# Four gated attention and expert layers on 8 cores: second weights loaded early, expert rows turned on TensorE, last values in 4 products

## The chip, the cores and the metric

The kernel runs on all 8 cores of one Trainium2 chip (4 cores to a die). Each core takes an eighth of the batch, 8 sequences of 64 rows, with all weights; the cores don't talk to each other. The metric is the device time of the slowest core in microseconds, the median over runs.

## What is computed

Four layers, each an attention over a given context and then a mixture of experts, both added to x through a gate. Each core has x of 512 rows by 128 columns, in 4 tiles of 128 rows.

```python
x = x + tanh(g_xattn[0]) * L0_xattn(layernorm(x), ctx, ...)   # 16 heads
x = x + tanh(g_ffn[0])   * L0_ffn(layernorm(x), ...)          # 32 experts, top 6, one shared
x = x + tanh(g_xattn[1]) * L1_xattn(layernorm(x), ctx, ...)   # 16 heads
x = x + tanh(g_ffn[1])   * L1_ffn(layernorm(x), ...)          # 8 experts, top 2, shared
x = x + tanh(g_xattn[2]) * L2_xattn(layernorm(x), ctx, ...)   # 8 heads
x = x + tanh(g_ffn[2])   * L2_ffn(layernorm(x), ...)          # 8 experts, top 2, shared
x = x + tanh(g_xattn[3]) * L3_xattn(ctx, layernorm(x), mask, ...)  # 2 heads
x = x + tanh(g_ffn[3])   * L3_ffn(layernorm(x), ...)

def L3_xattn(x, latents, mask, ...):          # keys and values of the context and of the rows themselves
    kv = concatenate([layernorm(x) @ Wkv.T, ln @ Wlkv.T], axis=1)
    q, k, v = heads(ln @ Wq.T), heads(kv[:, :128]), heads(kv[:, 128:])
    attn = softmax(where(mask_and_ones, rmsnorm(q) @ rmsnorm(k), -big))
    return (attn @ v) @ Wo.T + bo

def L3_ffn(h, ...):                            # 4 experts of 256 hidden columns, top 2
    hid = relu(layernorm(h @ w1[e]) * ln_g[e] + ln_b[e])
    return layernorm(sum_of_top2(gate * (hid @ w2[e])))
```

## The kernel before

**Stages.** The phases are A0, F0, A1, F1, A2, F2, A3, F3 (attention and experts of the four layers). The 4 tiles go in two groups g of 2 tiles (256 rows), so there are 16 stages such as A3.0 and A3.1, and the attention of one group runs beside the experts of the other. Every engine has one hand-written order of the steps of all stages (the tables TENSOR_ORDER, SCALAR_ORDER, VECTOR_ORDER, POOL_ORDER): each word names a program and takes its steps up to the next `yield`. The engines meet only at semaphores, so the order of a table sets what an engine is held up by.

**Gated experts (F0 to F2).** An expert is a chunk of 128 hidden columns: TensorE makes two products of 128x256 (L1701, L1702), ScalarE a tanh (L1774), VectorE two products (L1823, L1830), PoolE the scaling with the expert's weight (L1810), TensorE the products down to the rows (L1727), all of a group added up in one PSUM bank. Six times, once a group and layer, a product of a tile of zeros (L1724) opens that bank before the first of them. The expert weights of F0 and F1 go through DRAM: SP stores `cw_rows` to `c_scratch` and loads it back spread over all partitions (`spread_weights`). SP issues every load of the kernel in one order: first the inputs and the weights of F0, then, as soon as TensorE has turned the last layer's keys (`k3T_psum`), the rows of F0.0 and the weights of F1 in three pieces, later those of F2 and F3.

**Context.** Keys and values of the four layers are made in the first 40 us. In the last layer the values of the context are eight products (L1324) into the lower 64 rows of two PSUM banks, four tiles by two sequences; ScalarE copies them at L1343. The rows' own values are made in A3.0 and A3.1 at L1391, two products a tile, both into the upper 64 rows, and ScalarE copies them at L1505.

**Last experts (F3).** The gains and biases of the hidden norm come as columns (`cols`). During F2 the kernel prepares them: PoolE multiplies the identity with the gains (L2314), TensorE's two products of 128x512 with ones (L2053) give the gains on every partition, VectorE multiplies w1 with them (`w1g`, L2298), and TensorE turns the biases (L2059), which ScalarE copies at L2075. `w1g` is used at L2196 and the biases at L2181, both in the last group. L2140 and L2144 are the forms and the router's logits of F3.

**Start.** VectorE clears `vd_small` (L2577) and the padding of the context tiles and weights (L2567, L2570), makes the statistics of the context and of the first rows, and one of two spread products of the first keys (L881), the other by PoolE. PoolE makes the identity (L2506) and the diagonal tile (L2520 to L2529). TensorE multiplies the identity with itself 14 times (L805) while it waits. The first scores are L912.

Of the kernel before, what the change touches and what calls it, by code (L numbers as in the profile page):

```python
# [7 lines left out]
F32 = mybir.dt.float32  # L8
# [53 lines left out]
keysA0*2 A0.0 keysA0 A0.0 keysA2 A0.0 keysA1 A0.0 keysA1 keysA2*2 A0.0 keysA2 A0.0*2 keysA2 A0.0 keysA3 keysA2*3  # L62
frontF0.0 A0.1 frontF0.0 keysA3 A0.1 upF0.0*2 keysA3 upF0.0 frontF0.0 A0.1 downF0.0 upF0.0*3 A0.1 upF0.0 A0.1 upF0.0*2
A0.1 upF0.0 A0.1 upF0.0 downF0.0 A0.1 upF0.0*2 downF0.0*5 upF0.0 downF0.0 frontF0.1 upF0.0 frontF0.1 upF0.0 downF0.0
upF0.0 downF0.0*2 upF0.1 downF0.0*4 upF0.1 downF0.0*2 upF0.1 frontF0.1 upF0.1*2 A1.0 downF0.1 A1.0 upF0.1 A1.0
upF0.1*2 A1.0 upF0.1*2 A1.0 upF0.1 downF0.1 A1.0 upF0.1 downF0.1 A1.0 upF0.1 A1.0 downF0.1*2 A1.0*2 upF0.1 A1.0
downF0.1*3 A1.0 upF0.1 downF0.1 upF0.1 downF0.1*2 frontF1.0 upF0.1 frontF1.0 downF0.1 upF1.0 downF0.1*5 upF1.0*4 A1.1
upF1.0 frontF1.0 A1.1 upF1.0 A1.1 upF1.0 downF1.0 upF1.0 downF1.0 A1.1 upF1.0 A1.1 upF1.0 downF1.0 A1.1 upF1.0
downF1.0*2 A1.1 upF1.0 A1.1 upF1.0 A1.1*2 upF1.0 A1.1 upF1.0 downF1.0*2 A1.1 downF1.0*3 upF1.0 downF1.0 upF1.0
frontF1.1 downF1.0*2 frontF1.1 downF1.0 upF1.1 downF1.0*4 upF1.1*2 frontF1.1 upF1.1 downF1.1*2 A2.0 upF1.1 A2.0*2  # L70
upF1.1 A2.0*2 upF1.1 downF1.1 upF1.1*2 A2.0 downF1.1*2 A2.0 upF1.1 A2.0 upF1.1 A2.0 upF1.1*2 A2.0 upF1.1 downF1.1
A2.0*2 downF1.1 upF1.1 A2.0 upF1.1 downF1.1 upF1.1*2 downF1.1 frontF2.0 downF1.1*2 frontF2.0 downF1.1*7 upF2.0
frontF2.0*2 upF2.0*2 A2.1 downF2.0 A2.1 frontF2.0 A2.1 upF2.0 A2.1*2 upF2.0 frontF2.0 upF2.0 downF2.0 frontF2.0 A2.1
downF2.0*2 upF2.0 prepare A2.1*2 upF2.0 A2.1*2 prepare upF2.0 A2.1*2 downF2.0*2 A2.1 downF2.0*3 prepare frontF2.1*2
prepare A3.0 upF2.1 A3.0 prepare A3.0 frontF2.1 prepare frontF2.1 upF2.1*2 downF2.1 upF2.1 A3.0 frontF2.1 A3.0*2
# [476 lines left out]
def sync_program(nc, sp, K):  # L552
    A = K.A

    def load(dst, name, sem):
        sp.dma_start(dst, A[name]).then_inc(sem, 16)

    def load_experts(p):

        J, n = CHUNKS[p], PIECES[p]  # L560
        for i in range(n):
# [2200 lines left out]
```

## Time and profile before

| | us |
|---|---|
| median of 3 runs | 260.37 (260.27 to 261.13) |
| span of the profiled execution, core 7 | 259.1 |
| spans of the other cores | 256.9 to 259.0 |
| TensorE busy | 241.4 |
| VectorE, ScalarE, PoolE busy | 194.0, 106.9, 106.3 |

The time of a run is taken around the span on the slowest core. A product in float32 shows as two records. Of a group of records the views give the start and the busy time; the slot, from its start to the start of the next group, is what the group holds TensorE for, as the records overlap.

### The profile page before, as it was taken

The numbers are of one execution on the slowest core, as the hardware profiler recorded it, in microseconds if no ns is written. First come the engines' busy times: TensorE is split into PE (matmuls) and PEld (weight loads), VectorE is DVE, ScalarE is ACT, GpSimd is POOL, SyncE is SP. The second block draws the span as 40 slices with busy tenths as digits, with TensorE's granted clock in tenths as the row PEclk, the third lists the DMA queues.
The fourth block names the chain that finished last, engine by engine and source line by source line (L and its number), as shares of the span: only waits on it lengthen the run. The fifth ranks groups of instructions, "written<-read, shape, count | busy, mean of one in ns | idle before, by whom it ended". The sixth has DMA issues, their size and how long they took to land.

```text
span 259.1 us, 5579 instructions; the slowest of 8 cores (256.9 to 259.1 us)
## 1 busy us (share of the span) xinstructions
PE 241.4 (93%) x2000; PEld 195.2 (75%) x2000; DVE 194.0 (75%) x684; ACT 106.9 (41%) x246; POOL 106.3 (41%) x163
## 2 busy tenths in 40 slices
PE   7889999999999999999999999999999998798891
PEld 7536766899759998688988888888975786476571
DVE  7793689978889568985797987756668679655865
ACT  2366753613136323454213543244515651476050
POOL 2536304784208845076421664570026614601511
PEclk9999999999999999999999999999999999689997
DMA  6996002998049000159105000000000000000001
GB/s 143 260 347 204 4 0 49 228 296 311 0 119 210 5 0 1 39 151 376 38 2 138 27 3 0 4 0 3 3 0 1 1 3 0 1 3 0 1 13 30
DMA packets 6667, 19.51 MB, mean 75 GB/s; under 512 B 1664, under 2 KB 2608, under 8 KB 6256
## 3 DMA queue, kind: packets, MB, share of 16 engines
q1 hardware_dynamic: 6640, 19.16, 25.4%
q8 instruction: 16, 0.26, 0.4%
q14 instruction: 11, 0.09, 0.1%
HBM read 18.81 MB, written 0.34 MB: 74 GB/s over the span
## 4 chain that ended last, share of the span: by engine, by line
PE 78%; DVE 11%; ACT 5%; issue 4%; POOL 1%; POOLq 0%; DVEq 0%
PE ps L1701 14%; PE ps L1727 14%; PE ps L1702 12%; PE ps L929 3%; PE ps L912 3%; PE ps L752 3%; PE ps L920 3%; PE ps L1142 1%; PE ps L2100 1%; PE ps L2196 1%; PE ps L2218 1%; PE ps L1391 1%; PE ps L2110 1%; PE ps L1389 1%; PE ps L1113 1%
## 5 line engine op out<-in xcount | busy, mean ns | idle before, releaser
L1810 POOL TENSOR_TENSOR work<-work 128x256 f32<-128x256 f32 x64 | 45.5, 732 | 50.5 <-DMA work<-c_scratch 25.7
L1774 ACT ACTIVATE work<-ps 128x256 f32<-128x256 f32 x88 | 33.1, 383 | 60.6 <-PE ps L1702 60.5
L1823 DVE SCALAR_TENSOR_TENSOR work<-work,ps 128x256 f32<-128x256 f32 x88 | 36.5, 415 | 18.0 <-ACT work L1774 17.7
L1727 PE MATMUL ps<-raw,work 128*128 128x128 f32 x352 | 47.6, 276 | 0.0
L1727 PEld LDWEIGHTS ps<-raw,work 128*128 128x128 f32 x352 | 44.9, 192 | 2.0 <-POOL work L1810 0.3
L1701 PE MATMUL ps<-yT_expert,raw 128*128 128x256 f32 x144 | 45.0, 394 | 0.8 <-ACT vd L1343 0.6
L1702 PE MATMUL ps<-yT_expert,raw 128*128 128x256 f32 x144 | 42.8, 379 | 0.0
L1830 DVE SCALAR_TENSOR_TENSOR work<-work,ps 128x256 f32<-128x256 f32 x88 | 36.6, 416 | 1.8
L1702 PEld LDWEIGHTS ps<-yT_expert,raw 128*128 128x128 f32 x144 | 27.4, 190 | 3.7
L1701 PEld LDWEIGHTS ps<-yT_expert,raw 128*128 128x128 f32 x144 | 22.9, 190 | 7.8 <-DVE work L1830 4.5
L684 POOL TENSOR_TENSOR raw<-raw,minus_half 128x2 f32<-128x2 f32 (+3 forms) x11 | 8.8, 802 | 31.6 <-DVE raw L716 20.3
L881 POOL TENSOR_TENSOR attn<-kT,diag 128x512 f32<-128x512 f32 x14 | 14.3, 1044 | 12.5 <-PE ps L912 10.7
L684 POOL TENSOR_TENSOR expert_rstd<-expert_rstd,minus_half 128x2 f32<-128x2 f32 x6 | 4.2, 702 | 22.5 <-DVE expert_rstd L671 22.5
L684 POOL TENSOR_TENSOR attention_rstd<-attention_rstd,minus_half 128x2 f32<-128x2 f32 x8 | 5.6, 700 | 15.1 <-DVE attention_rstd L671 15.1
L992 ACT ACTIVATE attn<-ps 128x1024 f32<-128x1024 f32 x8 | 8.2, 1026 | 7.9 <-PE ps L920 7.9
L1788 POOL TENSOR_TENSOR ys<-expert_yt,cw 128x256 f32<-128x256 f32 x14 | 8.8, 650 | 4.8 <-DVE cw L1989 3.6
L1701 PE MATMUL ps<-work,raw 128*128 128x256 f32 x32 | 10.1, 398 | 0.1
L929 PEld LDWEIGHTS ps<-vd_small,attn 128*64 128x64 f32 x256 | 8.1, 138 | 2.6 <-issue 1.5
L1035 DVE TENSOR_REDUCE attn<-ps 128x16 f32<-128x1024 f32 x8 | 9.7, 1216 | 0.0
L1702 PE MATMUL ps<-work,raw 128*128 128x256 f32 x32 | 9.5, 379 | 0.0
L912 PE MATMUL ps<-attn 64*64 64x512 f32 x64 | 8.7, 614 | 0.8 <-DVE attn L881 0.8
L929 PE MATMUL ps<-vd_small,attn 128*64 128x18 f32 x256 | 8.9, 212 | 0.4 <-ACT attn L992 0.3
(287 smaller groups left out, 445.5 us busy)
## 6 DMA issues: line engine op xcount, KB each, us to landing
work<-c_scratch SPq DMA_DIRECT2D x24, 256.0 KB, 6.4
raw<-in_experts SPq DMA_DIRECT2D x3, 1152.0 KB, 14.9
raw<-in_experts SPq DMA_DIRECT2D x4, 768.0 KB, 10.1
raw<-in_experts SPq DMA_DIRECT2D x2, 960.0 KB, 11.5
w_x<-in_w_x SPq DMA_DIRECT2D x1, 896.0 KB, 17.7
w_c<-in_w_c SPq DMA_DIRECT2D x1, 576.0 KB, 6.7
raw<-in_experts_up SPq DMA_DIRECT2D x1, 512.0 KB, 8.3
raw<-in_experts_down SPq DMA_DIRECT2D x1, 512.0 KB, 10.4
```

What stands on the lines that cost most here:

```text
L684: pool.tensor_tensor(out, source, K.minus_half[:, 0:source.shape[1]], ALU.pow).then_inc(ready, 1)
L881: return engine.tensor_tensor(K.v[p].kbd[i][:, y, :, :], K.kT[p][:, t, y, :].unsqueeze(1).to_broadcast([P, HP, SEQ]), K.diag[:, :].unsquee ...
L912: last = mm(bank[banks[x]][half(y), :], V.q[half(x), i * P + y * SEQ:i * P + (y + 1) * SEQ], kbd[half(x), y, :], start=True, stop=True)
L929: last = mm(bank[O_SMALL[i]][half(y), j * n:(j + 1) * n], V.pT[i][:, j, half(y)], K.vd[p][:, TG * g + i, y, j, :], start=True, stop=True)
L1035: dve.tensor_reduce(mx, scores_of(i), axis=AX.X, op=ALU.max).then_inc(steps.sem, steps.one())
L1701: mm(bank[:, 0:GC], weight(K, p, j, 0), moving, start=True, stop=True)
L1702: mm(bank[:, GC:2 * GC], weight(K, p, j, 1), moving, start=True, stop=True).then_inc(K.gu_psum.sem, 1)
L1727: last = nc.tensor.matmul(d_bank[:, i * P:(i + 1) * P], prod[:, i * P:(i + 1) * P], weight(K, p, j, 2), start=False, stop=j == J - 1 and i ...
L1774: act.activation(V.th[n % 3], K.bank[up_bank(p, g, j)][:, 0:GC], ACT.Tanh, scale=0.5).then_inc(K.th_ready.sem, 1)
L1810: pool.tensor_tensor(prod, prod, V.c[:, r, :], ALU.mult).then_inc(K.hid_made.sem, 1)
L1823: dve.scalar_tensor_tensor(out=V.gate[n % 2], in0=V.th[n % 3], scalar=1.0, in1=bank[:, 0:GC], op0=ALU.add, op1=ALU.mult).then_inc(K.gate_m ...
L1830: dve.scalar_tensor_tensor(out=V.prod[n % PRODS], in0=V.gate[n % 2], scalar=0.5, in1=bank[:, GC:2 * GC], op0=ALU.mult, op1=ALU.mult).then_ ...
```

## The change

- **Rows of the last experts.** One transpose on TensorE (16 columns of `cols`) and a copy by ScalarE make rows of the gains and biases; SP stores them to DRAM once, loads the gains back onto all partitions and the biases onto four, when F1 has ended. PoolE multiplies them with w1 in one product of 128x1024. L2053, L2059, L2314, L2298, L2075 and three memsets go.
- **Last values.** L1324 becomes four products of 128 rows in one bank, copied in two halves; the masks and keys are laid out to match. At L1391 the two products of a tile go to different halves of the rows, and ScalarE copies them in two pieces each.
- **Second weights.** Pieces 2 and 3 of F1's weights are issued as soon as the rows are stored, piece 1 when `k3T_psum` comes, ahead of the rows of F0.0.
- **Zero products** (L1724) and their tile go; the first product of a group opens the bank.
- **Memsets.** `vd_small` is cleared on PoolE; VectorE pads `w_c` first. The first wait of F0's chunks on the values is one per bank.
- **Warming.** Two identity products fewer at the start (12), four new ones (`warming`) in F3.0 and A3.1.
- **Four new order tables.**

In the last attention's first group (A3.0), TensorE's queue before, from the first product of ones, and after, from the transposes of the same rows:

```order
305 L2053 MATMUL ps<-raw 128x512
306 L752 MATMUL ps<-ident,attention_yt 128x128 x2
307 L1701 MATMUL ps<-yT_expert,raw 128x256
308 L1702 MATMUL ps<-yT_expert,raw 128x256
309 L1389 MATMUL ps<-w_x,yT_attention 128x256
310 L1391 MATMUL ps<-w_x,yT_attention 64x128 x2
311 L2053 MATMUL ps<-raw 128x512
312 L1389 MATMUL ps<-w_x,yT_attention 128x256
313 L1391 MATMUL ps<-w_x,yT_attention 64x128 x2
314 L752 MATMUL ps<-ident,ys 128x128 x2
315 L2059 MATMUL ps<-ident,raw 128x128 x2
316 L752 MATMUL ps<-ident,ys 128x128 x4
```

```order
298 L756 MATMUL ps<-ident,attention_yt 128x128 x2
299 L1718 MATMUL ps<-yT_expert,raw 128x256
300 L1719 MATMUL ps<-yT_expert,raw 128x256
301 L1402 MATMUL ps<-w_x,yT_attention 128x256
302 L1404 MATMUL ps<-w_x,yT_attention 64x128 x2
303 L756 MATMUL ps<-ident,ys 128x128 x2
304 L1402 MATMUL ps<-w_x,yT_attention 128x256
305 L1404 MATMUL ps<-w_x,yT_attention 64x128 x2
306 L756 MATMUL ps<-ident,ys 128x128 x4
```

L1389 and L1391 are now L1402 and L1404. The products of ones and the transposes of the biases are gone, and the chunk L1718, L1719 stands where L1701, L1702 stood.

At the end of the last gated experts, TensorE's queue before and after; `forms` and `router` belong to F3.0, `attention_yt` and `w_x` to A3.1:

```order
355 L2140 MATMUL ps<-forms,yT_expert 128x512 x2
356 L2144 MATMUL ps<-router,yT_expert 128x4 x2
357 L752 MATMUL ps<-ident,attention_yt 128x128 x2
358 L1389 MATMUL ps<-w_x,yT_attention 128x256
359 L1391 MATMUL ps<-w_x,yT_attention 64x128 x2
360 L1389 MATMUL ps<-w_x,yT_attention 128x256
```

```order
342 L2142 MATMUL ps<-forms,yT_expert 128x512 x2
343 L1392 MATMUL ps<-ident 128x128 x2
344 L2146 MATMUL ps<-router,yT_expert 128x4 x2
345 L756 MATMUL ps<-ident,attention_yt 128x128 x2
346 L1392 MATMUL ps<-ident 128x128 x2
347 L1402 MATMUL ps<-w_x,yT_attention 128x256
348 L1404 MATMUL ps<-w_x,yT_attention 64x128 x2
```

Two of the new identity products (L1392) stand ahead of the logits, two behind the transposes.

At the start, VectorE's queue before (its first rows, then those ahead of its first spread product) and after:

```order
1 L2577 MEMSET vd_small 128x2304
2 L2567 MEMSET w_first_c 32x256
3 L2567 MEMSET cT_first 32x512
4 L2549 BN_STATS cstats<-ctx 128x6 x4
```

```order
12 L2570 MEMSET ctxT 32x512
13 L2570 MEMSET cT_last 32x512
14 L2570 MEMSET w_c 32x1536
15 L2571 MEMSET zeros 128x128
16 L660 BN_STATS attention_stats<-X 128x6 x2
17 L881 TENSOR_TENSOR attn<-kT,diag 128x512
```

```order
1 L2555 MEMSET w_first_c 32x256
2 L2555 MEMSET cT_first 32x512
3 L2555 MEMSET w_c 32x1536
4 L2537 BN_STATS cstats<-ctx 128x6 x4
```

```order
16 L680 TENSOR_SCALAR attention_yt<-X,attention_mv,attention_rstd 128x128 x2
17 L2557 MEMSET ctxT 32x512
18 L2559 MEMSET cT_last 32x512
19 L886 TENSOR_TENSOR attn<-kT,diag 128x512 x2
```

The large memset has left VectorE, and the one of `w_c` stands in its place.

```diff
+downF2.1 A3.0*2 upF2.1 A3.0 upF2.1 downF2.1*6 F3.0*3 warming*2 F3.0 A3.1 warming*2 A3.1*2 F3.0*4 A3.1 F3.0 A3.1*2

 def sync_program
+    sp.wait_ge(K.affine_rows_made, 1)
+    sp.dma_start(K.affine_scratch.rearrange("x q p -> (x q) p"), K.affine_rows[:, :]).then_inc(K.affine_stored, 16)
+    load_experts(F1, first=1)
+    sp.wait_ge(K.k3T_psum, 1)
+    load_experts(F1, last=1)
     spread_weights(nc, sp, K, F0, 0)
-    sp.wait_ge(K.k3T_psum, 1)
-    load_experts(F1)
     spread_weights(nc, sp, K, F0, 1)
...
+    sp.wait_ge(K.affine_stored, 16)
+    sp.wait_ge(K.down_done.sem, K.down_done.ended(F1, 1))
+    sp.dma_start(K.w1g.rearrange("p e h -> p (e h)"),
+                 K.affine_scratch[0].rearrange("q p -> (q p)").unsqueeze(0).to_broadcast([P, Q3 * P]))\
+        .then_inc(K.gains_loaded, 16)
+    sp.dma_start(K.v[F3].bT[0:P:P // E3, :], K.affine_scratch[1].rearrange("(e c) p -> e (c p)", e=E3))\
+        .then_inc(K.biases_loaded, 16)

 def small_context_tensor
-        for _ in range(14):
+        for _ in range(12):

 def l3_context_tensor
     for t in range(TILES):
-        for y in range(2):
-            n = (2 * t + y) % 4
-            last = mm(K.bank[V3_BANKS[t // 2]][half(0), n * D:(n + 1) * D], c[:, t * P + y * SEQ:t * P + (y + 1) * SEQ],
-                      W["vc"], start=True, stop=True)
+        last = mm(K.bank[V3_BANK][:, t * D:(t + 1) * D], c[:, t * P:(t + 1) * P], W["vc"], start=True, stop=True)

+def warming_tensor(nc, pe, K):
+    for i in range(4):
+        yield
+        if i == 0:
+            attention_banks_free(pe, K, A3, 1)
+        nc.tensor.matmul(K.bank[CB][:, 0:P], K.ident[:, :], K.ident[:, :], start=True, stop=True)

 def l3_tensor
         for y in range(2):
-            last = mm(b[half(1), (2 + y) * D:(3 + y) * D], ...
+            last = mm(b[half(1 - y), (2 + y) * D:(3 + y) * D], ...

 def l3_scalar
-        act.activation(K.vd[A3][half(1), TG * g + i, :, :, 0:DH2],
-                       bank[QKV_L3[i]][half(1), 2 * D:4 * D]..., ACT.Copy)
+        for y in range(2):
+            last = act.activation(K.vd[A3][half(1 - y), TG * g + i, y, :, 0:DH2],
+                                  bank[QKV_L3[i]][half(1 - y), (2 + y) * D:(3 + y) * D]..., ACT.Copy)

 def experts_up_tensor
-        if p == F0 and g == 0 and j == 0:
-            pe.wait_ge(K.v2_ready, TILES)
-            pe.wait_ge(K.v3_ready, 1)
+        if (p, g) == (F0, 0) and j < len(UP_BANKS):
+            if UP_BANKS[j] == V3_BANK:
+                pe.wait_ge(K.v3_ready, 1)
+            else:
+                pe.wait_ge(K.v2_ready, max(t for t in range(TILES) if V2_BANKS[t] == UP_BANKS[j]) + 1)

 def experts_down_tensor
-        if j == 0:
-            nc.tensor.matmul(d_bank[:, 0:GC], K.zeros[:, 0:P], K.zeros[:, :], start=True, stop=False)
...
-                                    start=False, stop=j == J - 1 and i == TG - 1)
+                                    start=j == 0 and i == 0, stop=j == J - 1, skip_group_check=True)

 def l3_prepare_tensor
+    nc.tensor.transpose(bank[0:2 * Q3, 0:P], K.cols[:, at:at + 2 * Q3], K.ident[:, :]).then_inc(K.affine_psum, 1)
...
-        nc.tensor.matmul(bank, K.ones, K.gain_rows.rearrange("p q d -> p (q d)"), start=True, stop=True)\
-            .then_inc(K.gains_psum, 1)
-    for c in range(2):
-        last = nc.tensor.transpose(bank[:, c * P:(c + 1) * P], K.bpad[:, c, :], K.ident[:, :])

 def l3_prepare_pool
-        pool.tensor_tensor(K.gain_rows, K.ident[:, :].unsqueeze(1).to_broadcast([P, 4, P]), ...
+    pool.wait_ge(K.gains_loaded, 16)
+    pool.wait_ge(K.w3_steps, 3)
+    pool.tensor_tensor(K.w1g, K.w1g, K.w1, ALU.mult).then_inc(K.w1g_made, 1)

 def constants_pool
+    yield
+    pool.memset(K.vd_small[:, :, :], 0.0).then_inc(K.cleared, 1)

 def padded_vector
-    for tile in (K.w_first_c, K.cT[A0]):
+    for tile in (K.w_first_c, K.cT[A0], K.w_c):
```

## Rows read from the trace of the kernel before

**Rows 1.** The page, part 1 and the clock slices of part 2.

```profile
PE 241.4 (93%) x2000; PEld 195.2 (75%) x2000; DVE 194.0 (75%) x684; ACT 106.9 (41%) x246; POOL 106.3 (41%) x163
PEclk9999999999999999999999999999999999689997
```

**Rows 2.** Windows of core 7: length, PE busy (records), clock, DMA share, GB/s.

```profile
32.00:192.00 160.00, 158.48 (x1383) 1.00 0.28 81
192.00:200.00 8.00, 6.92 (x35) 1.00 0.00 1
200.00:218.00 18.00, 17.51 (x132) 1.00 0.01 1
...
222.00:224.00 2.00, 2.00 (x8) 0.59 0.00 0
```

**Rows 3.** The cores view, cores 0 and 7.

```profile
core 0: 257.3 us, clock 0.997
...
core 7: 259.1 us, clock 0.982
```

**Rows 4.** Timeline, core 7, PE, 220 us: start, length, line, what, [idle before].

```profile
220.29 0.41 PE L752 MATMUL ps<-ident,attention_yt 128*128 128x128 f32 x2 [0.91 <-DVE attention_yt L676]
...
221.36 0.70 PE L1389 MATMUL ps<-w_x,yT_attention 128*128 128x256 f32 x2 [0.66 <-ACT yT_attention L762]
```

**Rows 5.** The same timeline, PE, 32 to 40.

```profile
32.15 1.96 PE L1324 MATMUL ps<-w_c,cT_last 128*64 128x128 f32 x16
34.03 0.70 PE L953 MATMUL ps<-yT_attention,w_first 128*128 128x256 f32 x2
35.30 0.67 PE L1701 MATMUL ps<-yT_expert,raw 128*128 128x256 f32 x2 [0.57 <-ACT vd L1343]
...
39.83 0.28 PE L1724 MATMUL ps<-zeros 128*128 128x256 bf16 x1
39.95 0.61 PE L1727 MATMUL ps<-raw,work 128*128 128x128 f32 x4
```

**Rows 6.** The same timeline, PE, 195 to 200.

```profile
195.56 0.65 PE L1391 MATMUL ps<-w_x,yT_attention 128*64 128x128 f32 x4
196.15 1.12 PE L2053 MATMUL ps<-raw 128*128 128x512 f32 x2
197.11 0.59 PE L1389 MATMUL ps<-w_x,yT_attention 128*128 128x256 f32 x2
...
198.49 0.38 PE L2059 MATMUL ps<-ident,raw 128*128 128x128 f32 x2
199.44 0.63 PE L752 MATMUL ps<-ident,ys 128*128 128x128 f32 x4 [0.56 <-ACT raw L2075]
```

**Rows 7.** The same timeline, all engines, the start.

```profile
1.35 1.98 DVE L2577 MEMSET vd_small<- 128x2304 f32 x1 [1.35 <-PEq L2755]
...
11.51 2.04 POOL L881 TENSOR_TENSOR attn<-kT,diag 128x512 f32<-128x512 f32 x2 [1.74 <-ACT kT L846]
...
14.25 1.09 PE L912 MATMUL ps<-attn 64*64 64x512 f32 x8 [0.75 <-DVE attn L881]
```

**Rows 8.** Groups by shape: busy us, mean ns of one; idle before, releaser.

```profile
L1113 PE MATMUL ps<-w_c,ctxT 128*64 128x256 f32 x32 | 3.9, 385 | 0.0
...
L1505 ACT ACTIVATE vd<-ps 64x256 f32<-64x256 f32 x4 | 1.4, 376 | 0.1
```

**Rows 9.** The line view of VectorE's L881: ns min/median/max.

```profile
L881 DVE TENSOR_TENSOR attn<-kT,diag x2: 657/1052/1448, 12.7 to 14.9; 128x512 f32<-128x512 f32 x2
```

**Rows 10.** Timeline of SP, PoolE and PE, 39 to 52, and the DMA issues.

```profile
39.51 1.17 SPq L609 DMA_DIRECT2D c_scratch<-cw_rows  x2
...
48.06 2.80 POOL L1810 TENSOR_TENSOR work<-work 128x256 f32<-128x256 f32 x4 [1.04 <-DMA work<-c_scratch]
...
51.52 0.61 PE L1727 MATMUL ps<-raw,work 128*128 128x128 f32 x4
...
raw<-in_experts SPq DMA_DIRECT2D x3, 1152.0 KB, 14.9
```

More of the change, by code:

```diff
@@ L67 @@
[L67 to L71, printed above, removed]
@@ L519, in carve @@
         K.std = V.take(b, TG, P)
-        early = Views()
-        early.at[id(b)] = (V.at[id(b)] - 2 * GC - TG * P - E3 * HID3 - E3 * GC)
-        K.gain_rows, K.bpad, K.ones = early.take(b, 4, P), early.take(b, 2, P), early.take(b, P)
         V.mixed, V.onorm = V.take(b, GROUPS, TG, D), V.take(b, GROUPS, TG, D)
@@ L556, in load, with load_experts @@
         sp.dma_start(dst, A[name]).then_inc(sem, 16)
-    def load_experts(p):
+    def load_experts(p, first=0, last=None):
         J, n = CHUNKS[p], PIECES[p]
-        for i in range(n):
+        for i in range(n)[first:last]:
             lo, hi = (x * J // n * 3 * P for x in (i, i + 1))
@@ L1366, in l3_context_vector @@
     dve.wait_ge(K.fill, FILLED)
-    dve.tensor_scalar(K.mb[:, :, 0:SEQ], K.mask, 1.0, MASKED, ALU.subtract, ALU.mult).then_inc(K.maskbias, 1)
+    for y in range(2):
+        last = dve.tensor_scalar(K.mb[half(y), :, half(y)], K.mask[half(y)], 1.0, MASKED, ALU.subtract, ALU.mult)
+    last.then_inc(K.maskbias, 1)
 def l3_context_pool(nc, pool, K):
@@ L1399, in scores @@
                 last = mm(bank[S_L3[i][h]][half(y), 0:KEYS3], V.q[half(h), i * P + y * SEQ:i * P + (y + 1) * SEQ],
[L1400 removed]
+                          K.k3[half(h), t, 2 * y:2 * y + 2, :].rearrange("p c k -> p (c k)"), start=True, stop=True)
         last.then_inc(K.s_psum.sem, 1)
@@ L1504, in l3_scalar @@
         yield
-        act.activation(K.vd[A3][half(1), TG * g + i, :, :, 0:DH2],
-                       bank[QKV_L3[i]][half(1), 2 * D:4 * D].rearrange("p (y h d) -> p y h d", y=2, h=2), ACT.Copy)\
-            .then_inc(K.vlat_ready.sem, 1)
+        for y in range(2):
+            last = act.activation(K.vd[A3][half(1 - y), TG * g + i, y, :, 0:DH2],
+                                  bank[QKV_L3[i]][half(1 - y), (2 + y) * D:(3 + y) * D].rearrange("p (h d) -> p h d", h=2),
+                                  ACT.Copy)
+        last.then_inc(K.vlat_ready.sem, 1)
     yield
@@ L2565, in padded_vector @@
     yield
-    for tile in (K.w_first_c, K.cT[A0]):
+    for tile in (K.w_first_c, K.cT[A0], K.w_c):
         dve.memset(tile[DC:P, :], 0.0).then_inc(K.padded, 1)
     yield
-    for tile in (K.cT[A1], K.cT[A3], K.w_c):
-        dve.memset(tile[DC:P, :], 0.0).then_inc(K.padded, 1)
-    dve.memset(K.zeros[:, :], 0.0).then_inc(K.padded, 1)
+    dve.memset(K.cT[A1][DC:P, :], 0.0).then_inc(K.padded, 1)
+    yield
+    dve.memset(K.cT[A3][DC:P, :], 0.0).then_inc(K.padded, 1)
 def values_cleared_vector(nc, dve, K):
-    yield
-    dve.memset(K.vd_small[:, :, :], 0.0).then_inc(K.cleared, 1)
     yield
```

188 lines of the change are left out of this document (80 added, 108 removed).

## The prediction, made blind

> **What bounds the kernel now.** I read four views. The page's first parts come first: TensorE (PE) is busy for 93% of the span, and its granted clock stands at full in every slice but three [rows 1]. The windows view says where the other 7% is: of the 160 us from 32 to 192 only 1.5 us are idle, from 192 to 200 1.1 us of 8 [rows 2]. So from 32 to about 217 us PE is the bound, and a PE product that goes away there is worth its slot (the time from its start to the start of the next one), as long as no chain of other engines takes over. Before 32 us and after 217 us it is not the bound. The cores view shows the last piece: core 7 takes 259.1 us, core 0 257.3 us, and core 7 has the lower mean clock, 0.982 against 0.997 [rows 3].  The windows put the loss at one place: core 7's granted clock is 0.59 from 222 to 224 us [rows 2], which is the lower level (1.2 GHz) for most of that stretch. Before it fell PE waited twice, 0.91 us for the rows of the last attention (L752) and 0.66 us for their transpose (L1389) [rows 4]. The metric is the slowest core, so this loss is in it. The profiled span is 259.1 us; the median of the runs is 260.37 us, so 1.3 us lie around the span. I take changes off 260.4.
>
> **The change, part by part.**
>
> *Clock.* Four PE products that compute nothing for the result (two go ahead of L2144, two behind the transposes of L752, where rows 4 show PE waiting) are 0.22 us each by the slot of a 128x128 product, 0.88 us in all. The waits of 0.91 and 0.66 us cover them: cost 0, and 0.9 us if no wait were there. If the clock then stays up on every core, the slowest core is like core 0: 259.1 - 257.3 = **1.8 us** gained; if not, 0. I take 1.8, as over half of the idle time ahead of the fall is filled, and core 0 shows that the stretch can be passed without a fall.
>
> *Zero products (L1724).* Six go, one per group of the three gated layers. One slot is 39.83 to 39.95, 0.11 us [rows 5]. 6 x 0.11 = **0.66 us**, all in the dense part.
>
> *Values of the last context (L1324).* Eight products into 64 rows, 16 records, take 32.15 to 34.03 = 1.89 us [rows 5]. Four into 128 rows have 8 records of the same 0.12 us: 0.94 us less. Behind them PE waited 0.57 us at L1701 for ScalarE's copy L1343 [rows 5]; after the change the first chunks wait for other banks only, which may give that back too, and the two copies of ScalarE that replace one read half as many columns each. I take **0.95 us**, bounds 0.5 and 1.5.
>
> *Rows of the last experts.* The second of two products L2053 holds PE from 196.15 to 197.11, 0.96 us, and the first is its like; the two transposes L2059 start at 198.49, and with the wait for ScalarE's copy L2075 behind them (0.56 us) the next group starts at 199.44, 0.95 us [rows 6]. All three go: 0.96 + 0.96 + 0.95 = 2.87 us. What replaces them is one transpose near 16 us (0.11 us), two loads, and one PoolE product of 128x1024. PoolE's price for that is not in the trace; it lies between twice and four times its 128x512 product (1.02 us each, two of them in 2.04 us [rows 7]), 2 to 4 us. Only the last group of the last experts needs it, behind the whole last attention, and PoolE is busy 41% of the span [rows 1], so I cost it at nothing; without that cover it would be all of the 2 to 4 us. The memsets and the copy that VectorE loses are worth nothing there either, since VectorE isn't last.
>
> *Values of the last attention (L1391).* They keep their number, but the two of a tile now go to different halves of the PSUM rows. The nearest row for two halves side by side is L1113: 32 records of 256 columns in 3.9 us, 0.12 us each [rows 8], where a record that wide takes 0.22 us alone. L1391's group of four takes 195.56 to 196.15, 0.59 us [rows 6]; half of it is 0.29 us. Two groups lie in the dense part: 0.59 us. The other two lie in the last attention's chain, 0.3 to 0.6 us, but ScalarE now copies these values in four pieces of half the columns where it had two of 376 ns (L1505, [rows 8]), between steps that the experts wait for: between nothing and 0.75 us more. I set that pair at 0, bounds -0.4 and +0.4.
>
> *How much of it counts.* The zero products and L1324 lie where PE waits for nothing: 0.66 + 0.95 = 1.6 us in full. The other 2.87 + 0.59 = 3.5 us lie between 192 and 200 us, where PE already idles 1.1 us of 8 [rows 2] and the last attention's chain (normalise, project, square, power, transpose) runs beside it. Removing filler exposes that chain; a new order can pull later products forward, as PE is busy for 17.5 of the 18 us behind it [rows 2]. With neither proof I take half, **1.7 us**, ends 0 and 3.5.
>
> *Start.* VectorE's memset of vd_small (1.98 us from 1.35) goes to PoolE, and the padding of w_c goes ahead of the context's statistics, so VectorE is free when the first keys come. PE's first scores (L912) start at 14.25 [rows 7], when VectorE's spread product is ready; that product took 1448 ns beside PoolE's and 657 ns alone [rows 9]. PoolE's start at 11.51 says when the keys were there. Started then, VectorE's product and PoolE's first one are done by 12.5 to 13.2: 1.0 to 1.7 us earlier. Against this a 128x512 product (0.9 us, as L2053) that stood ahead of L912 now stands behind it. And PoolE now makes the diagonal tile ahead of the identity, so PE's first products start about 1.1 us later; two of them fewer give most of it back. Net **0.4 us**, bounds -0.3 and 0.8.
>
> The Trainium skill (SBUF — State Buffer, "SBUF: two separate sides") says that VectorE with two SBUF inputs and GpSimd hold one pair of ports as an exclusive lock, so that one waits for the whole instruction of the other. The doubled time of that product agrees with it [rows 9]. By that rule the four first spreads would run one after the other however early VectorE is ready, and in the worst turn VectorE's would still end near 14.2; the start term would be 0 and the sum 0.4 us less.
>
> *Early second weights.* Two pieces of the second layer's weights no longer wait for the last keys; the first piece goes ahead of the first spread of expert weights on SP's queue. No PE product of the second layer waits for a load in the trace of before, so the early ones gain nothing. The one that now stands ahead costs nothing as long as the rows have slack (last rival).
>
> *Order tables.* I give them nothing of their own beyond the terms above.
>
> Sum: 1.8 + 1.6 + 1.7 + 0.4 + 0 = 5.5 us, and 260.4 - 5.5 = **254.9 us**.
>
> **The rivals.**
>
> *The clock falls all the same.* Eight cores have to pass, and the metric needs only one that doesn't. For it: of cores that run the same program with almost the same waits some fell and some didn't [rows 3], and the pairs of L1391 take PE work out of the stretch just behind. Against: 0.88 us of products in 1.6 us of waits. Time: 254.9 + 1.8 = 256.7 us.
>
> *The late chain decides.* The 1.7 us are not had: 256.6 us. For it: the idle 1.1 us at 192 to 200. With a fallen clock as well, 258.4 us.
>
> *All of it counts.* The new order closes the gaps: 254.9 - 1.8 = 253.1 us. For it: the dense products that follow.
>
> *The change does not do what it says for the time.* The new orders bring stalls that eat the dense gain (3.3 us) and the clock falls: 260.0 us.
>
> *Slower.* One mechanism: SP now waits for the transposed rows, and then queues 1152 KB pieces ahead of the stores and loads of the first layer's expert weights. SP issued those stores at 39.51 (their rows go out and come back), PoolE's first scaling started at 48.06, and the first PE product that needs it at 51.52 [rows 10]. A scaling takes 0.7 us, so there are 2.7 us of slack. Three pieces issued together took 14.9 us at the median [rows 10], so one takes at most 5 us. One piece, issued two to three microseconds ahead of the stores, has half its way behind it by then: late by 2 to 3 us, about the slack. If the transposed rows came so late (behind about 25 us) that all three pieces stood ahead, 15 us, PE would stop for 15 - 2.7 = 12 us: 254.9 + 12 = 267 us. The order has the transpose near 16 us, which speaks against it.
>
> **How the numbers follow.** Forecast 0.50, clock falls 0.20 (a fifth of it with the late chain), late chain alone 0.12, all of it 0.12, change without effect 0.03, slower 0.03. The range reaches from 252.7 (all of it, and 0.4 us of the start's upper bound) to 258.0, just short of clock and chain together, which leaves out about one in ten on both sides, and more for what I haven't seen. A measurement of this kernel can tell about 0.3% (0.8 us) from no change. Faster by more: 0.94; within it: 0.03; slower: 0.03.
>
> **What would show it.** In the profile after: no core with a granted clock below full between 210 and 250 us, and the cores' spans within 1 us of each other (clock). No product of 128x512 between 185 and 200 us, and PE's idle time there no more than 2 us (late part; if it rises to 4, the chain took over). The first scores at 13.5 to 14 us (start). PoolE's first scaling at or before 48 us and no PE wait ahead of the routed products (queue). Each pair of the last attention's values in 0.3 us (pairs). The prediction is wrong if the clock falls on one core, if PE's idle time moves from the filler to a new wait in the last two attentions, or if the first weights come late.

## The result, and the profile after

The changed kernel takes 249.49 us (median of 4 runs, 248.97 to 250.87) beside 260.75 us for the kernel before on the same chip. The ratio is 0.956, with a 95% interval of 0.952 to 0.960. So it is faster by about 11.3 us. The runs x1, x3, x5 and x12 below each had one execution of 284 to 293 us in the chip's slow state, and all medians are of the others. I had forecast 254.9 us with a range of 252.7 to 258.0; the direction was right, the size was half of what came, and the time lies outside the range.

The page after, part 1 and the clock slices:

```profile
PE 232.5 (94%) x1985; PEld 190.5 (77%) x1985; DVE 192.0 (77%) x680; ACT 107.7 (43%) x251; POOL 108.3 (44%) x161
PEclk9979999999999999999999999999999999999998
```

Against [rows 1], the two slices with a lower clock near 222 us are gone, and one has come near 14 us. The cores view:

```profile
core 0: 248.1 us, clock 0.989
core 1: 246.2 us, clock 0.996
...
core 3: 245.5 us, clock 0.994
```

Cores without a fall of the clock take 245.5 to 246.6 us; before they took 256.9 to 257.3. The gain is thus not a matter of the one slow core: every core is 9 to 14 us faster. The same windows as [rows 2], now of core 3:

```profile
32.00:192.00 160.00, 158.73 (x1399) 1.00 0.23 70
192.00:200.00 8.00, 7.74 (x67) 1.00 0.00 0
```

Here lies the fault of my reading. From 32 to 192 us PE was busy for 158.48 us before and is busy for 158.73 us now, so the share of busy time says that nothing was to be had. But there are 1399 records now and 1383 before, and the end comes much earlier. A record's busy time grows with a short loss of time behind it: the same pair of records shows 0.70 us busy where its slot is 0.54 us and 0.59 where its slot is 0.43 (L1718 at 72.75 and at 73.72 us in the last fence below). What counts is the slot, and what it has over the shortest slot of its kind. I added that up over each whole trace, on cores whose clock does not fall (except where noted), with the shortest slot per record that any of these traces shows for each line:

```
us lost over the shortest slots    0-32   32-64  64-160  160-192  192-end   all   span
before, core 0                      7.4    2.7    4.9     2.3      12.2     29.4  257.3
new code, old orders, core 3        7.1    2.7    5.9     3.2      10.4     29.3  254.2
old code, new orders, core 7 (1)    7.5    4.2    2.3     2.3      13.7     30.0  259.1
changed, core 3                     6.1    1.7    2.6     2.5       6.7     19.6  245.5
(1) one fall of the clock, at 201 us
```

Such a count depends on how the kinds are set: with the shortest slot taken for each line alone or for each line and shape, the same traces give 8 to 9 us of lost time won back and 4 to 5 us of work, and the numbers of a window move by up to 2.5 us, most at the start. Which kernel loses more in a window from 32 to 192 us stays the same.

PE's work at shortest slots fell from 220.8 to 217.7 us (3.1 us, with the 0.9 us of warming counted in), and the lost time from 29.4 to 19.6 us. Between core 0 before and core 3 after lie 11.8 us: by this count 9.8 are lost time that came back, 3.1 are work, and 1.1 go off, as PE's first product starts later. About 0.8 of the 9.8 are the pairs of L1391, whose records are the same and follow each other faster; these I had priced. For the rest my sum was made almost wholly of work.

Not all of the lost time was hidden from the windows. From 32 to 192 us it was: lost time fell by 3.1 us and idle time by 0.6 (1.9 to 1.3). But behind 192 us lost time fell by 5.5 us, and 3.3 of these are plain idle time of PE, 12.2 us on core 0 before and 8.9 on core 3 after, with 5.5 behind the last product in both. One stretch of it, before and after:

```profile
218.00:230.00 12.00, 9.49 (x58) 1.00 0.01 2
218.00:230.00 12.00, 10.82 (x91) 1.00 0.01 3
```

The late part of core 3 after, to be read beside [rows 4] and [rows 6]:

```profile
187.68 0.60 PE L1718 MATMUL ps<-yT_expert,raw 128*128 128x256 f32 x2
...
188.54 0.65 PE L1402 MATMUL ps<-w_x,yT_attention 128*128 128x256 f32 x2
189.13 0.44 PE L1404 MATMUL ps<-w_x,yT_attention 128*64 128x128 f32 x4
189.50 0.44 PE L756 MATMUL ps<-ident,ys 128*128 128x128 f32 x2
...
209.84 0.61 PE L1392 MATMUL ps<-ident 128*128 128x128 f32 x4
210.28 0.51 PE L2146 MATMUL ps<-router,yT_expert 128*128 128x4 f32 x4
210.89 0.41 PE L756 MATMUL ps<-ident,attention_yt 128*128 128x128 f32 x2
211.14 0.61 PE L1392 MATMUL ps<-ident 128*128 128x128 f32 x4
211.96 0.70 PE L1402 MATMUL ps<-w_x,yT_attention 128*128 128x256 f32 x2 [0.21 <-ACT yT_attention L766]
```

A pair L1404 takes 0.37 us to the next group (0.58 before), and the waits of 0.91 and 0.66 us have become one of 0.21. PoolE's product with w1, on core 3:

```profile
L2302 POOL TENSOR_TENSOR raw<-raw x1: 2367/2367/2367, 196.2 to 196.2; 128x1024 f32<-128x1024 f32 x1
```

That is within the 2 to 4 us that I had set, and nobody waits for it.

### The profile page after: what moved, and what is told of

The parts are those of the page before. It is cut to its first block, busy times and chain, and to the rows that moved or that the text cites. A ratio compares the mean times of both kernels' runs of the same rounds, so it can differ in the third digit from the quotient of the medians.

```text
span 248.1 us, 5550 instructions; the slowest of 8 cores (245.5 to 248.1 us)
## 1 busy us (share of the span) xinstructions
PE 232.5 (94%) x1985; PEld 190.5 (77%) x1985; DVE 192.0 (77%) x680; ACT 107.7 (43%) x251; POOL 108.3 (44%) x161
## 4 chain that ended last, share of the span: by engine, by line
PE 83%; DVE 7%; ACT 3%; issue 3%; DMA 2%; POOL 1%; POOLq 0%; SPq 0%; DVEq 0%
PE ps L1739 16%; PE ps L1718 15%; PE ps L1719 14%; PE ps L934 3%; PE ps L925 3%; PE ps L917 3%; PE ps L756 3%; DMA X<-in_x 2%; PE ps L1188 2%; PE ps L1107 2%; PE ps L1147 1%; PE ps L2142 1%; PE ps L2198 1%; PE ps L2112 1%; PE ps L2220 1%
## 5 line engine op out<-in xcount | busy, mean ns | idle before, releaser
L1739 PE MATMUL ps<-raw,work 128*128 128x128 f32 x352 | 47.1, 277 | 0.0
L1718 PE MATMUL ps<-yT_expert,raw 128*128 128x256 f32 x144 | 43.9, 387 | 0.3 <-DVE work L1842 0.3
L1719 PE MATMUL ps<-yT_expert,raw 128*128 128x256 f32 x144 | 42.8, 379 | 0.0
L1719 PEld LDWEIGHTS ps<-yT_expert,raw 128*128 128x128 f32 x144 | 27.4, 190 | 3.7
L1718 PEld LDWEIGHTS ps<-yT_expert,raw 128*128 128x128 f32 x144 | 23.2, 190 | 4.2 <-DVE work L1842 2.1
L1718 PE MATMUL ps<-work,raw 128*128 128x256 f32 x32 | 9.7, 386 | 0.2 <-ACT work L1771 0.2
L1719 PE MATMUL ps<-work,raw 128*128 128x256 f32 x32 | 9.5, 379 | 0.0
L992 ACT ACTIVATE attn<-attn 128x1024 f32<-128x1024 f32 x8 | 8.4, 1055 | 2.0 <-DVE attn L1052 1.8
## 6 DMA issues: line engine op xcount, KB each, us to landing
work<-c_scratch SPq DMA_DIRECT2D x24, 256.0 KB, 5.1
```

Source lines behind the costliest of these rows:

```text
L1718: mm(bank[:, 0:GC], weight(K, p, j, 0), moving, start=True, stop=True)
L1719: mm(bank[:, GC:2 * GC], weight(K, p, j, 1), moving, start=True, stop=True).then_inc(K.gu_psum.sem, 1)
L1739: last = nc.tensor.matmul(d_bank[:, i * P:(i + 1) * P], prod[:, i * P:(i + 1) * P], weight(K, p, j, 2), start=j == 0 and i == 0, stop=j == ...
```

## The experiments

The line numbers of each kernel are its own. All ratios are to the kernel before.

**The tables apart from the code.** Two kernels cross the new and old code with the new and old orders. The edit of the first, for TensorE:

```diff
-keysA0 A0.0 keysA0*2 A0.0*2 keysA2*2 prepare A0.0 keysA1 A0.0 keysA2 ...
+keysA0*2 A0.0 keysA0 A0.0 keysA2 A0.0 prepare keysA1 A0.0 keysA1 keysA2*2 ...
```

> The changed code (transposed rows, four products for the last values, no zero products, early weights, PoolE memset, warming) with the four order tables of the kernel before; only the steps that came or went are taken out or put in. Theory A (the edits did it, the tables nothing): as the changed kernel, 249.5 us. Theory B (of the 11 us the removed and shortened products are 5.4 us by their slots, the tables took the rest out of waits): 249.5 + 5 = 254.5 us, with PE's waits of 0.8 to 1.4 us between 190 and 240 us back in the trace. My forecast of 254.9 us for the whole change is close to what theory B says of this kernel.

Measured: 258.22 us, ratio 0.988 (0.985 to 0.992). Of the 11.3 us the new code alone gives about 3. Theory A falls; theory B said 254.5, and even that was too low by nearly 4 us. Two places show what the old order does with the new code. Behind the first chunks, where L1324's sixteen records had stood, PE now runs out of work:

```profile
35.54 0.59 PE L1724 MATMUL ps<-yT_expert,raw 128*128 128x256 f32 x2
37.65 0.38 PE L1697 MATMUL ps<-ident,route 128*32 128x128 f32 x2 [1.52 <-DVE route L1960]
```

The routing on VectorE is not ready before 37.6 us, whatever PE does ahead of it (37.7 in the changed kernel). At the transposes ahead of it this kernel is 2.4 us before the old one (34.67 us; core 0 of the kernel before has them at 37.11), behind it only 1.0 us (L1744 at 38.98 against L1727 at 39.96): the wait gives 1.5 us back. In the changed kernel the first scores of the next tiles stand ahead of the routing's transposes, and its wait there is 0.59 us. And cores 0 and 2 show a fall of the clock at 9 us and take 256.0 and 256.3 us, the others 254.2 to 254.8. The kernel x6 below, which shares the old order of the start, has such falls on three more cores, and the traces of the changed kernel and of x3, x4 and x5, with the new start, have none at 9 us. That the order brings them is likely, but which step of it does was not tried.

```diff
 kernel before, TENSOR_ORDER (cut)
-keysA0*2 A0.0 keysA0 A0.0 keysA2 A0.0 keysA1 A0.0 ...
+keysA0 A0.0 keysA0*2 A0.0*2 keysA2*2 A0.0 keysA1 A0.0 ...
```

> The kernel before with the four order tables of the changed one (the ones products, the transposes of the biases and their copies put in near their old places; the last context's values stay ahead of the first chunks; no warming). Theory A: as the kernel before, 260.4 us. Theory B: the waits go although all products stay, 260.4 - 5 = 255.5 us.

Measured: 264.16 us, ratio 1.013 (1.010 to 1.016). This is slower than before; neither theory allowed that. The table above says where: between 64 and 160 us the new orders save the old code 2.6 us just as they save the new code 3.3, but from 32 to 64 and behind 192 us they lose 3.0, and the first product comes 1.1 us later. Two waits of core 7 stand at the steps that only the old code has, behind the eight value products and ahead of the transposes of the biases (line numbers here are 4 below those of the kernel before, so these are L1701 and L2059, and VectorE's L2294 is its product with w1):

```profile
37.48 0.67 PE L1697 MATMUL ps<-yT_expert,raw 128*128 128x256 f32 x2 [1.20 <-ACT vd L1339]
201.39 0.57 PE L2055 MATMUL ps<-ident,raw 128*128 128x128 f32 x2 [1.78 <-DVE raw L2294]
```

The clock also falls on every core (mean 0.978 to 0.988), on this one at 201.6 us, behind the second of them, and on five also near 15 us. So code and orders are not two terms that add: -3 us for the code, +3 for the orders and, together, -11.

**The orders by stretch.** In these three, the steps of one stretch stand in the relative order of the kernel before, on all four engines, and the rest as in the changed kernel. A single engine's table could not be exchanged, as the four then wait for each other in a circle; which engine's table brings most was therefore not tried.

```diff
 first edit, from F2.1 on (TensorE, cut)
-prepare downF2.0*3 frontF2.1 prepare frontF2.1 prepare A3.0 upF2.1 A3.0 frontF2.1 A3.0
+prepare downF2.0*3 prepare*2 frontF2.1*2 A3.0 upF2.1 A3.0*2 frontF2.1*2
```

> The changed kernel with its own orders up to F2.1 (about 184 us), and from there on the steps of every engine in the relative order of the kernel before. By PE's slots the old orders with the new code lose 10.4 us between 192 us and the end, the new ones 6.7 us. Theory G (the new late order is worth that 3.8 us by itself): 249.5 + 3.8 = 253.3 us. Theory H (the late waits hang on where the dense part leaves off, and the late order is worth little): within 1 us of 249.5.

Measured: 253.06 us, ratio 0.970 (0.966 to 0.974): +3.6 us, as theory G. The middle core is 4.4 us slower than that of the changed kernel (250.6 against 246.2), so the medians, in which two executions of the changed kernel have a fallen clock, say rather too little.

```diff
 second edit: the old orders, from F2.1 on
-prepare frontF2.1*2 A3.0 upF2.1 A3.0*2 frontF2.1*2 upF2.1*2 downF2.1 upF2.1 A3.0
+prepare frontF2.1*2 A3.0 upF2.1 A3.0 frontF2.1 A3.0 frontF2.1 upF2.1 downF2.1 upF2.1 frontF2.1
```

> The counterpart: new code, the old orders up to F2.1, from there on the new relative order. Theory G: 258.4 - 3.8 = 254.6 us. Theory H: within 1 us of the 258.4 of the run with old orders throughout.

Measured: 258.23 us, ratio 0.990 (0.987 to 0.992). Theory G wanted 254.6. Cores 3 and 6 take 252.7 us, 1.5 us less than with the old orders throughout, but on the other six the clock falls near 195 us, and on three of these also at 9 us, as in the run with old orders throughout. Core 0:

```profile
192.62 0.58 PE L1667 MATMUL ps<-router,yT_expert 128*128 128x8 f32 x4 [0.56 <-ACT yT_expert L773]
194.68 0.66 PE L760 MATMUL ps<-ident,attention_yt 128*128 128x128 f32 x2 [1.49 <-DVE attention_yt L684]
195.14 1.06 PE L1722 MATMUL ps<-yT_expert,raw 128*128 128x256 f32 x2
```

PE waits 0.56 and then 1.49 us, and the next product of 128x256 takes 0.85 us where it takes 0.43 at the full clock. So the new late order is worth 1.5 us here where the clock holds, not 3.8, and nothing in the median. It probably counts on an earlier start of the last attention than the old dense order gives it; no run takes this apart.

```diff
 third edit, from the first of A1.0 on (TensorE, cut)
-A1.0 downF0.1 A1.0 upF0.1 A1.0 upF0.1*3 A1.0 upF0.1 A1.0 downF0.1*3
+A1.0 downF0.1 A1.0*2 upF0.1*2 A1.0 upF0.1*2 A1.0 upF0.1 downF0.1
```

> The version with VectorE's turn moved (248.7 us), in which on all four engines the steps between the first of A1.0 (about 58 us) and the first of F2.1 (about 184 us) stand in the relative order of the kernel before; start and late part keep the new order. By PE's slots the windows from 64 to 160 us lose 5.9 us with the old orders and 2.6 us with the new ones (2.3 us when the new orders run the old code). Theory M (this loss is the order's own): 248.7 + 3.3 = 252.0 us. Theory N (it hangs on what the start hands over): within 0.7 us of 248.7. A fall of the clock behind 184 us, as in the run with only the late order new, would add 1.7 us or more on single cores and would say that the late part hangs on the dense one.

Measured: 258.11 us, ratio 0.985 (0.981 to 0.989), well above both theories. On core 4, which has no fall ahead of the end, the span is 253.3 us, 7 us above the base, which is the version with VectorE's turn moved (below). The lost time is 7.1 us from 64 to 160 (2.7 in the base) and 4.9 from 160 to 192 (2.5), of which 3.3 us are two waits, at 78 and at 189 us, that neither parent has: in this stretch the kernel with old orders throughout (core 3) has no wait over 0.3 us, and the base (core 4) none over 0.2. The two waits:

```profile
79.46 1.09 PE L927 MATMUL ps<-ident,attn 128*128 128x128 f32 x8 [1.50 <-ACT attn L994]
191.02 0.71 PE L1741 MATMUL ps<-raw,work 128*128 128x128 f32 x4 [1.45 <-DVE work L1844]
```

The second stands where the old order hands over to the new one, the first 20 us behind the other such seam. Without these two, 2.7 us are left from 64 to 160 us, where theory M said 3.3. That is near it, but the run doesn't isolate the order of this stretch, as the waits that mixing brought are as large as what was to be measured. On four cores a fall of the clock near 193 us comes on top.

**Does filler count?** Three products of 128x512 that nothing reads, where the products of ones had been:

```diff
-A3.0 upF2.1 A3.0 frontF2.1 A3.0 frontF2.1
+A3.0 upF2.1 A3.0 filler*3 frontF2.1 A3.0 frontF2.1
+    nc.tensor.matmul(K.bank[R_BANK], K.ident[:, :], K.forms[:, :], start=True, stop=True)
```

> The changed kernel with three products of 128x512 that nothing reads (3 x 0.95 = 2.85 us of PE), put in A3.0 at about 189.5 us, where the kernel before had its products of ones and the transposes of the biases (2.87 us). Theory E (all of it counts, the last attention's chain has slack there): 249.5 + 2.85 = 252.3 us. Theory F (half counts, as I forecast): 249.5 + 1.4 = 250.9 us.

Measured: 251.68 us, ratio 0.964 (0.962 to 0.967).

```profile
189.46 2.84 PE L1391 MATMUL ps<-forms,ident 128*128 128x512 f32 x6
192.14 0.38 PE L756 MATMUL ps<-ident,ys 128*128 128x128 f32 x2
```

The three take 2.68 us. The fastest core takes 248.1 us where the fastest of the changed kernel takes 245.5, and the middle cores differ by 2.6 us too. The medians differ by 2.2, which alone would lie between the theories (252.3 and 250.9). But no core of the four executions here has a mean clock below 0.994, and two executions of the changed kernel have cores at 0.988 and 0.989; against its other two (248.97 and 249.07) the difference is 2.7 us. Theory E holds: with these orders all of it counts. Theory F, my half, doesn't.

**The clock.**

```diff
 def warming_tensor
     for i in range(4):
         yield
-        nc.tensor.matmul(K.bank[CB][:, 0:P], K.ident[:, :], K.ident[:, :], start=True, stop=True)
```

> The changed kernel without its four warming products. Theory C (they keep the clock up, as I forecast): a granted clock below full at 205 to 215 us on some cores, as before at 222 us, and the slowest core 1.8 us later: 251.3 us. Theory D (the waits there have become short enough without them): no fall between 30 and 240 us on any core and 249.1 to 249.5 us, that is 0 to 0.4 us less, as two of them stood on PE's path.

Measured: 250.86 us, ratio 0.961 (0.958 to 0.964), 1.4 us more than with them. Cores 2 and 3 fall, the others don't:

```profile
core 1: 245.5 us, clock 0.994
core 2: 248.5 us, clock 0.985
```

and on core 2 it is behind the two waits that the warming fills (timeline, then windows: length, PE busy, clock):

```profile
211.68 0.41 PE L756 MATMUL ps<-ident,attention_yt 128*128 128x128 f32 x2 [0.54 <-DVE attention_yt L680]
212.74 0.70 PE L1399 MATMUL ps<-w_x,yT_attention 128*128 128x256 f32 x2 [0.66 <-ACT yT_attention L766]
213.37 0.56 PE L1401 MATMUL ps<-w_x,yT_attention 128*64 128x128 f32 x4
213.86 1.22 PE L1399 MATMUL ps<-w_x,yT_attention 128*128 128x256 f32 x2
```

```profile
214.00:216.00 2.00, 2.00 (x8) 0.50 0.00 0
```

Core 1 is as fast as the best core with warming, so the four products cost nothing. The counterpart puts them into the kernel before:

```diff
-F3.0*3 A3.1*3 F3.0*5
+F3.0*2 warming*2 F3.0 A3.1 warming*2 A3.1*2 F3.0*5
```

> The kernel before with nothing but the four warming products (two ahead of the last logits, two behind the transposes of the last attention). Theory K (PE's waits there let the clock fall): no core with a fall at 222 us, every core at 257 to 257.5 us, median 260.4 - 1.8 = 258.6. Theory L (the fall comes from elsewhere): falls as before, median 260.4.

Measured: 259.17 us, ratio 0.994 (0.991 to 0.996), that is 1.7 us less. In the profiled execution all cores take 256.8 to 257.3 us, and none falls before its last products:

```profile
core 0: 256.8 us, clock 0.999
...
core 7: 256.9 us, clock 0.995
```

In two of the five executions single cores still have a mean clock of 0.988 or 0.989 and take 257.7 to 258.0 us (where in the run isn't on record). So the four products make a fall rarer, and that they rule it out is not shown. With that limit theories C and K hold.

**The start.** VectorE's edit:

```diff
-cleared normA0.1*2 padded*2 spread*2
+cleared normA0.1*2 padded spread*2 padded
```

> The changed kernel with one edit of VectorE's order: its two first spread products stand ahead of the memset of cT_last instead of behind it, so VectorE is free 0.5 us earlier, at about 11.6 us. On core 0 of the changed kernel VectorE was ready at 12.124 and PoolE's second spread product had begun at 12.122; VectorE's took 1.59 us, the first scores came at 13.86 and the clock fell at 13.95. On core 3 VectorE was ready at 11.998, its product took 0.70 us, scores at 12.85, no fall. Theory I (whole instructions take turns, and the turn decides): VectorE's first product ends 0.5 to 0.6 us behind PoolE's first on all eight cores, no fall of the clock at 14 us, slowest core 246 to 246.5 us and a median near 247.7. Theory J (the spread of the cores is from the loads, not from the turn): spans as before this edit, median 249.5.

Measured: 248.74 us (248.41 to 248.90), ratio 0.953 (0.951 to 0.956), 0.75 us less than the changed kernel and the fastest version. Slowest core 246.5, no fall at 14 us on any. Theory I's number for the median (247.7) was too low: 2.2 us lie around the slowest span here, where I had counted 1.4. The changed kernel's spread products of cores 0 and 3 (durations in ns, then first and last start):

```profile
L886 POOL TENSOR_TENSOR attn<-kT,diag x2: 1041/1042/1042, 11.1 to 12.1; 128x512 f32<-128x512 f32 x2
L886 DVE TENSOR_TENSOR attn<-kT,diag x2: 678/1132/1587, 12.1 to 13.6; 128x512 f32<-128x512 f32 x2
```

```profile
L886 POOL TENSOR_TENSOR attn<-kT,diag x3: 1042/1042/1492, 11.1 to 14.0; 128x512 f32<-128x512 f32 x3
L886 DVE TENSOR_TENSOR attn<-kT,diag x2: 705/1116/1528, 12.0 to 12.6; 128x512 f32<-128x512 f32 x2
```

On core 3 VectorE is there at 12.00, while PoolE's first product runs, gets the next turn and is done at 12.70; PoolE's second then takes 1492 ns. On core 0 VectorE is there 0.12 us later, PoolE's second has begun, and VectorE's takes 1587 ns and ends at 13.71. PE's scores start at 13.86 instead of 12.85, and behind that wait the clock falls (windows of core 0):

```profile
12.00:14.00 2.00, 0.17 (x5) 0.99 0.98 326
14.00:16.00 2.00, 2.00 (x9) 0.50 1.00 347
```

Cores 4 and 5 of the changed kernel have the same slow turn: PE waits 1.83 us there too, has its scores at 13.61 and 13.68, and the clock holds. With the edit, on core 0 as on the others, VectorE's product never stands behind two of PoolE's:

```profile
L886 POOL TENSOR_TENSOR attn<-kT,diag x3: 1037/1484/1547, 12.0 to 14.9; 128x512 f32<-128x512 f32 x3
L886 DVE TENSOR_TENSOR attn<-kT,diag x2: 692/1110/1529, 11.9 to 12.5; 128x512 f32<-128x512 f32 x2
```

The theory's "0.5 us behind PoolE's first" was met on two cores only; on the other six VectorE went first and PoolE's took 1.55 us. Either way the later of the two ends 1.6 us behind the start of the first (2.6 in the slow turn).

So the part of theory I on the turns is shown: the wait of 1.83 us stands on 3 of 8 cores of the changed kernel and on none of 24 in this version and the two built on it that keep its start (x9, x10). That the turn also decides on the fall of the clock is not shown. Of the ten cores with that wait in the traces of the changed kernel and of x3, x4 and x5, one has the fall. Cores without a fall are no faster here than in the changed kernel (245.4 to 246.5 against 245.5 to 246.6), and the two executions of the changed kernel without a fallen core take 248.97 and 249.07 us, 0.2 and 0.3 us more than this median. Nor is the turn all that differs: PoolE starts on the first keys between 10.9 and 11.8 us, depending on the core, so part of the spread is there before the turn, as theory J had it.

The remaining three use this version (248.74 us) as their base.

```diff
 x11
-    pool.memset(K.vd_small[:, :, :], 0.0).then_inc(K.cleared, 1)
+    dve.memset(K.vd_small[:, :, :], 0.0).then_inc(K.cleared, 1)
```

> The same version with the large memset of vd_small back on VectorE, as its first instruction (1.98 us), ahead of the three paddings (2.1 us). The context's statistics then start at about 5.3 us where they started at 3.8 us; if VectorE's chain sets the start, the first scores come 1.4 us later and the end does: 250.1 us. If the loads or PoolE set it: 248.7 us.

Measured: 252.77 us, ratio 0.967 (0.964 to 0.969). That is above the 250.1 us of either theory. Cores 0 and 5, with no fall, take 248.0 us, 2 us more; on the other six the clock falls between 9 and 12 us. VectorE's chain does set the start, and the memset is worth 2 us there and 4 in the median.

```diff
 x10
+        if j == 0:
+            nc.tensor.matmul(d_bank[:, 0:GC], K.zeros[:, 0:P], K.zeros[:, :], start=True, stop=False)
```

> The same version with the six products of a tile of zeros put back (0.11 us each, 0.66 us of PE) and the memset of that tile on VectorE. If PE is the bound in the dense part as before: 248.7 + 0.66 = 249.4 us. If the new orders have left waits behind these products: 248.7 to 249.0 us.

Measured: 249.54 us, ratio 0.954 (0.952 to 0.956): 0.8 us more, and 0.7 more than x9, the next run, which was taken on the same chip. They count in full.

```diff
 x9
-    load_experts(F1, first=1)
-    sp.wait_ge(K.k3T_psum, 1)
-    load_experts(F1, last=1)
     spread_weights(nc, sp, K, F0, 0)
+    sp.wait_ge(K.k3T_psum, 1)
+    load_experts(F1)
```

> The version with VectorE's turn moved, and SP's order of before: all three pieces of the second layer's weights behind the keys of the last layer and behind the first rows of F0.0. My forecast gave the early pieces nothing, as no PE product waits for them: 248.7 us, within 0.3. Rival: the routed weights' rows get through a quieter memory (the pieces are done by 36 us instead of overlapping the spread loads from 42 us on), so PoolE's scalings and with them PE between 45 and 65 us come later without it: 249.2 to 250 us.

Measured: 248.80 us, ratio 0.952 (0.949 to 0.954). No difference, so the rival falls.

## Why the prediction was wrong, point by point

- **Order tables: "I give them nothing of their own".** This is the step that failed. With the new code they are worth 8.4 us (0.988 to 0.956 of the kernel before, and the same between cores without a fall), with the old code they cost 3. I had read in [rows 2] that only 1.5 of 160 us were idle and took that for PE's limit. The slots held 4.9 us more than their shortest from 64 to 160 us, which the busy time of the windows doesn't show, and 12.2 behind 192 us, of which more than half was idle time that the same view does show and that I left without a price. Of the 8.4 us the late order alone makes 3.6 (x5); how the rest divides over the start and the dense part is counted from slots, not isolated.
- **The sum of 5.5 us for the edits.** The kernel that has them with the old orders gained 3.0 us (x1). There the terms were too high by 2.5 us: in part removed work came back as a wait (1.5 us at the routing), in part the clock fell at the start instead. The two errors go against each other, and that the forecast missed by 5.4 us and no more is partly luck.
- **The late part: "I take half, 1.7 us".** The filler shows that all of it counts with the new orders. With the old orders about half did: from the first product L1389 of A3.0 to the start of the last product the kernel before takes 56.3 us (core 0), the new code with the old orders 54.4 (core 3), 1.9 us less and near my 1.7, and the changed kernel 51.4 (core 3). So half was right for the order that I had in view and wrong for the one that came with the change. The rival "all of it counts" (253.1 us) was the nearest, and still short by the tables' share.
- **Clock, 1.8 us.** Right in mechanism and size: 1.7 us in the kernel before, 1.4 in the changed one. The risk that it falls on some core all the same came true in another place, at the start, where I had not looked for it, on core 0 in the profiled execution.
- **Zero products, 0.66 us:** right, 0.7 to 0.8 measured. **L1324, 0.95 us:** the group takes 0.89 us instead of 1.89, right; that the wait behind it might come back was said for ScalarE's copy, and it was the routing chain on VectorE that did it, with the old orders (1.52 us).
- **Pairs of L1391:** 0.21 us each instead of 0.29, and nothing was given back by ScalarE.
- **Start, 0.4 us:** the scores begin 1.4 us earlier on core 3 and 0.4 us earlier on core 0. I had weighed the two turns, but not that each core takes its own and that the metric takes the worst. The Trainium skill (SBUF — State Buffer, "SBUF: two separate sides") has a VectorE instruction with two SBUF inputs and a GpSimd one that reads SBUF hold their shared ports as an exclusive lock for a whole instruction. The trace agrees: 692 to 705 ns for a product that has its turn, 1587 for one that waits for PoolE's of 1042. By that rule I had VectorE's product end near 14.2 us in the worst turn and the term at 0; on core 0 it ends at 13.71, and the scores start at 13.86. My price of the memset was too low as well: alone it is worth 2 us.
- **PoolE's product with w1, early weights, SP's queue:** cost nothing, as forecast. SP stores the first rows 0.46 us earlier than in [rows 10], so the slower case did not come near. Its queue, core 3:

```profile
16.68 18.93 SPq L557 DMA_DIRECT2D raw<-in_experts  x3
39.05 1.18 SPq L613 DMA_DIRECT2D c_scratch<-cw_rows  x2
```

Of the signs by which I wanted to check, some came: the late idle time (0.26 us from 192 to 200, against "no more than 2") and PoolE's first scaling (47.84 us, against "at or before 48"). Others did not: the cores' spans lie 2.6 us apart and not within 1, the clock fell on one core, and a pair of values takes 0.37 us and not 0.3.

## What to carry to other kernels

Where an engine is "busy 99%", compare each group's slot with the shortest slot of its kind before calling it the bound: here the slots from 32 to 192 us held 9.9 us of lost time where the windows showed 1.9 idle. Price the idle time outside that stretch as well, since an order can win that too. Price a removal of filler together with the order that is to close up behind it, since either alone gave 3 us or cost 3. Look at every core and not only the profiled one, because the metric takes the worst of eight.

## What the runs showed that I had not expected

- Products behind others with a smaller tile of weights are slower. Between 32 and 190 us in the kernel before, all 15 pairs L1701 that stand directly behind products with 64 rows or columns of weights (scores, values) have a slot of 0.51 to 0.54 us; the 6 behind the 128x128 transposes L920 have 0.43. The shape is not all: of the 64 pairs behind other products, 10 have 0.51 us or more as well. The changed kernel's trace shows it too (slots 0.54 and 0.43 for the same line, L1718):

```profile
71.73 1.09 PE L917 MATMUL ps<-attn 64*64 64x512 f32 x8
72.75 0.70 PE L1718 MATMUL ps<-yT_expert,raw 128*128 128x256 f32 x2
73.29 0.59 PE L1719 MATMUL ps<-yT_expert,raw 128*128 128x256 f32 x2
73.72 0.59 PE L1718 MATMUL ps<-yT_expert,raw 128*128 128x256 f32 x2
74.15 0.59 PE L1719 MATMUL ps<-yT_expert,raw 128*128 128x256 f32 x2
```

  The new orders have 7 such pairs instead of 15, some 0.9 us. This was counted, not tried by a run of its own.
- Core 0 ends 2.6 us behind core 3, with the keys at the same time (11.12 us) and VectorE 0.1 us later at the start: its scores come 1.0 us later by the turn, and the clock falls behind them. Cores 4 and 5, with the same turn and no fall, end 1.0 and 0.8 us behind core 3.
- Without the warming, the clock fell on two cores behind PE waits of 0.54 and 0.66 us with short products between them, and on the six others, with the same program, it did not. What decides between them stays open.
